# A mixture-of-experts stage: the next tile's token choice placed beside this tile's experts, and the scatter's transposes one batch ahead

**Profiler page.** How to read it: one execution, slowest core, us unless ns; L and a number is a source line. 1 busy time by engine, 2 the same in 40 slices (tenths; PEclk the granted TensorE clock), 3 DMA queues, 4 the chain that set the end, 5 groups by cost and what they waited for, 6 DMA issues and landing times. The chain is left out here.

```text
span 8149.9 us, 166818 instructions
## 1 busy us (share of the span) xinstructions
PE 6748.2 (83%) x67266; PEld 4385.1 (54%) x67266; DVE 5223.7 (64%) x9523; ACT 3678.6 (45%) x5957; POOL 1673.9 (21%) x1711
## 2 busy tenths in 40 slices
PE   6747669888878999989987999994788488877998
PEld 4526436666654666655554666662344255544766
DVE  4543378888837777742226777773788566657677
ACT  3422336666554666652223666664221244442222
POOL 2200011111121222210002222220444222211222
PEclk6757669899988999999987999996999688888999
DMA  4520011011014444430013444440000277740000
GB/s 139 162 57 0 16 27 22 20 29 28 21 29 104 109 107 102 104 92 5 0 26 86 110 106 103 105 102 12 0 1 1 56 146 146 141 94 9 7 7 12
DMA packets 597801, 496.98 MB, mean 61 GB/s; under 512 B 260894, under 2 KB 491094, under 8 KB 595318
## 3 DMA queue, kind: packets, MB, share of 16 engines
q1 hardware_dynamic: 588682, 482.32, 25.4%
q10 hardware_dynamic: 8400, 4.58, 0.2%
HBM read 420.96 MB, written 65.32 MB: 60 GB/s over the span
## 5 line engine op out<-in xcount | busy, mean ns | idle before, releaser
L3121 DVE TENSOR_REDUCE L_xattn_mx<-L_xattn_pm 128x1 f32<-128x386 f32 (+2 forms) x4096 | 2098.2, 571 | 662.1 <-PE L_xattn_pm L2985 659.5
L3091 ACT ACTIVATE L_xattn_E<-L_xattn_sc 128x800 f32<-128x800 f32 (+2 forms) x1664 | 1329.4, 837 | 885.2 <-PE L_xattn_sc L3028 694.1
L2985 PE MATMUL L_xattn_pm<-L_xattn_k,L_xattn_qb 128*128 128x386 bf16 (+2 forms) x4096 | 1231.9, 354 | 208.7 <-issue 130.9
L3028 PE MATMUL L_xattn_sc<-L_xattn_QS,L_xattn_KS 128*128 128x200 bf16 (+4 forms) x9728 | 1077.8, 241 | 47.2 <-ACT L_xattn_E L3091 46.0
L3028 PEld LDWEIGHTS L_xattn_sc<-L_xattn_QS,L_xattn_KS 128*128 128x128 bf16 (+2 forms) x9728 | 709.4, 101 | 419.0 <-issue 217.4
L3013 PE MATMUL L_xattn_po<-L_xattn_E,L_xattn_v 128*9 128x100 f32 (+4 forms) x32768 | 927.0, 254 | 0.4 <-ACT L_xattn_E L3091 0.3
L3013 PEld LDWEIGHTS L_xattn_po<-L_xattn_E,L_xattn_v 128*9 128x9 f32 (+4 forms) x32768 | 670.6, 93 | 224.8 <-issue 167.8
L2985 PEld LDWEIGHTS L_xattn_pm<-L_xattn_k,L_xattn_qb 128*128 128x128 bf16 (+1 forms) x4096 | 397.7, 105 | 570.4 <-DVE L_xattn_mx L3121 312.7
L3091 ACT ACTIVATE L_xattn_E<-L_xattn_sc,L_xattn_biasT 128x800 f32<-128x800 f32 (+1 forms) x384 | 353.8, 926 | 380.0 <-PE L_xattn_sc L3028 376.7
L2935 POOL COPY L_xattn_v<-L_xattn_kv 128x1408 f32<-128x1408 f32 x96 | 130.5, 1360 | 1900.6 <-PE L_xattn_po L3013 1900.4
L299 DVE TENSOR_TENSOR l1f_h<-l1f_sg,l1f_u 128x400 f32<-128x400 f32 x256 | 145.6, 571 | 392.1 <-PE l1f_u L274 351.8
(11 more groups left out here) (611 smaller groups left out, 12134.0 us busy)
## 6 DMA issues: line engine op xcount, KB each, us to landing
L_xattn_KS<-kparts SPq DMA_DIRECT2D x576, 361.0 KB
L_xattn_kv<-in_ctx_dram SPq DMA_DIRECT2D x96, 704.0 KB
kparts<-l0a_part SPq DMA_DIRECT2D x32, 1083.0 KB, 5.4
L_xattn_k<-kparts SPq DMA_DIRECT2D x96, 361.0 KB
l0a_kc<-in_ctx_dram SPq DMA_DIRECT2D x32, 704.0 KB
L_xattn_QS<-L_xattn_qparts SPq DMA_DIRECT2D x768, 12.5 KB
L_xattn_KS<-L_xattn_ownparts SPq DMA_DIRECT2D x384, 25.0 KB
l1a_kdram<-l1a_kd SPq DMA_DIRECT2D x64, 117.2 KB
```

Of the source, the lines that this page charges most:

```text
L2985: nc.tensor.matmul(pm[bank][0:r, 0:width], qb16[p][:, w * WQ:w * WQ + r], k16[p][:, 0 if own else w // (H // 2), cols], start=True, stop=T ...
L3028: ins = nc.tensor.matmul(sc[n % 2][0:r, at:at + GC], KS[p][:, g, first[j]:first[j] + r], QSw[p][:, g * GC:(g + 1) * GC], start=True, stop= ...
L3091: nc.scalar.activation(E[n % NE][0:r, :].rearrange("s (e w) -> s e w", e=2), src, ACT.Exp, bias=0.0 if own else biasT[0:r, j, bass.ds(b, 1 ...
L3121: nc.vector.reduce_max(mx[p][0:r, w, c:c + 1], pm[bank][0:r, 0:min(KW, KEYS - c * KW)], AX).then_inc(z["emptied"], 1)
```

**Timings so far.**

| | before |
|---|---|
| three runs, us | 8134.72, 8149.32, 8157.13 (median 8149.32) |
| profiled execution, us | 8152.1 (span 8149.9) |
| this stage in the span, us | 624 to 932, four tiles of about 77 |
| engines busy over the whole span | TensorE 83%, VectorE 64%, ScalarE 45%, GpSimd 21% |
| engines busy in the second tile (700.6 to 778), us | TensorE 58.74, VectorE 20.84, ScalarE 19.41 |
| table loads of ScalarE in a tile | 2, of 1.28 us each |

**Task.**

```python
def _L0_ffn_ref(hidden_states, gate_w, Wg, Wu, Wd, Ws_g, Ws_u, Ws_d):
    b, s, d = hidden_states.shape            # 32, 100, 128
    e = gate_w.shape[0]                      # 16
    cap = int(s * F_C / e)                   # 12
    logits = jnp.einsum('bsd,ed->bse', hidden_states, gate_w)
    scores = jax.nn.softmax(logits, axis=-1).transpose(0, 2, 1)
    topk_w, topk_idx = jax.lax.top_k(scores, cap)
    x_tok = jnp.take_along_axis(hidden_states[:, None, :, :], topk_idx[..., None], axis=2)
    g = jnp.einsum('becd,efd->becf', x_tok, Wg)
    u = jnp.einsum('becd,efd->becf', x_tok, Wu)
    h = jax.nn.gelu(g, approximate=False) * u
    eo = jnp.einsum('becf,edf->becd', h, Wd) * topk_w[..., None]
    ...
    flat = flat.at[flat_idx].add(eo.reshape(-1, d))
    out = flat.reshape(b, s, d)
    gs = jnp.einsum('bsd,fd->bsf', hidden_states, Ws_g)
    us = jnp.einsum('bsd,fd->bsf', hidden_states, Ws_u)
    shared = jnp.einsum('bsf,df->bsd', jax.nn.gelu(gs, approximate=False) * us, Ws_d)
    return out + shared
...
x = _layernorm(x + _L0_ffn_ref(x, ...))
```

**Change tried.** The tile's buffers `xs`, `xg` and `ohw` become pairs. The loop over tiles is written out. The choice of tile i + 1 is cut into pieces (`front`) that each engine executes after the matching step of the experts of tile i; the first tile's choice is executed alone, as a tile -1 without experts. In the scatter, TensorE issues the transposes of batch b + 1 (`back`) before the matmuls of batch b (`scatter`). The bodies of `expert`, `down` and `take` are those of before with the tile's index and further waits across tiles. The scatter of a tile starts after the next tile's gather, since both use `pt`.

```diff
-        xs, xtm = s.sb("xs", [D, TT]), s.sb("xtm", [L, BT, D])
+        xs, xtm = [s.sb(f"xs{p}", [D, TT]) for p in range(2)], s.sb("xtm", [L, BT, D])
...
-        oh, ohw = s.sb("oh", [L, BT, E, CAP]), s.sb("ohw", [L, BT, E, CAP])
+        oh, ohw = s.sb("oh", [L, BT, E, CAP]), [s.sb(f"ohw{p}", [L, BT, E, CAP]) for p in range(2)]
...
-        xg, eog = s.sb("xg", [D, E, BT, CAP]), s.sb("eog", [D, BT, E * CAP])
+        xg, eog = [s.sb(f"xg{p}", [D, E, BT, CAP]) for p in range(2)], s.sb("eog", [D, BT, E * CAP])
...
-        def moving(n):
-            return xg[:, n].rearrange("d b c -> d (b c)") if n < E else xs[:, (n - E) * (TT // 2):(n - E + 1) * (TT // 2)]
+        has = lambda i: 0 <= i < NT
+        TILES = range(-1, NT)
+        two = lambda n, at: range(2 * (n - at), 2 * (n - at) + 2) if at <= n < at + BT // 2 else ()
+        def moving(i, n):
+            return xg[i % 2][:, n].rearrange("d b c -> d (b c)") if n < E else xs[i % 2][:, (n - E) * (TT // 2):(n - E + 1) * (TT // 2)]
...
-            with pe.Fori(0, NT) as i:
+            def front(i, k_):
+                for b in two(k_, 0):
+                    if b == 0:
+                        pe.wait_ge(q["staged"], i + 1)
+                        if i >= 2:
+                            pe.wait_ge(q["scopied"], (i - 1) * BT)
                     if b >= 2:
+                        pe.wait_ge(q["tcopied"], i * BT + b - 1)
+                    nc.tensor.transpose(pt[b % 2][0:L, 0:D], xs[i % 2][:, b * L:(b + 1) * L], k["ident"][:]).then_inc(q["turned"], 1)
+                if k_ == 4:
+                    pe.wait_ge(q["tcopied"], i * BT + BT)
+                    for b in range(BT):
+                        ins = nc.tensor.matmul(pt[0][0:L, b * E:(b + 1) * E], xs[i % 2][:, b * L:(b + 1) * L], gT[:], start=True, stop=True)
+                    ins.then_inc(q["scored"], 1)
+                if k_ == 8:
+                    pe.wait_ge(q["weighted"], i + 1)
+                    nc.tensor.transpose(pt[1][:, 0:L], sco[:].rearrange("t b e -> t (b e)"), k["ident"][0:L, 0:L]).then_inc(q["rowed"], 1)
+                if k_ == 11:
+                    pe.wait_ge(q["posed"], i + 1)
+                    nc.tensor.transpose(pt[0][0:L, 0:128], pos[:], k["ident"][:]).then_inc(q["posturned"], 1)
+                for b in two(k_, 14):
+                    if b == 0:
+                        pe.wait_ge(q["hot"], i + 1)
                     if b >= 2:
+                        pe.wait_ge(q["gcopied"], i * BT + b - 1)
                     nc.tensor.matmul(pt[b % 2][:, 0:E * CAP], xtm[:, b, :], oh[:, b].rearrange("t e c -> t (e c)"),
                                      start=True, stop=True).then_inc(q["gathered"], 1)
+            def down(i, n):
+                e, w = steps[n]
+                pe.wait_ge(q["multiplied"], i * NS + n + 1)
+                if n >= 2:
+                    pe.wait_ge(q["ecopied"], i * E + min(n - 1, E))
+                elif i:
+                    pe.wait_ge(q["added"], i)
...
+            def expert(i, n):
+                e, w = steps[n]
+                if n == 0:
+                    pe.wait_ge(q["gcopied"], (i + 1) * BT)
...
+            def back(i, b):
+                n = i * BT + b
+                if b == 0:
+                    pe.wait_ge(q["hotw"], i + 1)
+                    pe.wait_ge(q["ecopied"], (i + 1) * E)
+                    if has(i + 1):
+                        pe.wait_ge(q["gcopied"], (i + 2) * BT)
+                if b >= 2:
+                    pe.wait_ge(q["scopied"], n - 1)
+                for h in range(2):
+                    nc.tensor.transpose(pt[b % 2][0:HS, h * D:(h + 1) * D], eog[:, b, h * HS:(h + 1) * HS], k["ident"][:])
+                for h in range(2):
+                    ins = nc.tensor.transpose(pt[b % 2][0:HS, 2 * D + h * L:2 * D + (h + 1) * L],
+                                              ohw[i % 2][:, b, h * EH:(h + 1) * EH].rearrange("t e c -> t (e c)"), k["ident"][0:L, 0:L])
+                ins.then_inc(q["slotted"], 1)
+            def scatter(i, b):
+                n = i * BT + b
+                pe.wait_ge(q["scopied"], n + 1)
+                dst = pa[b // (BT // 2)][:, b % (BT // 2) * L:(b % (BT // 2) + 1) * L]
+                for h in range(2):
+                    ins = nc.tensor.matmul(dst, eoS[b % 2][:, h, :], owS[b % 2][:, h, :], start=False, stop=(h == 1), skip_group_check=True)
+                ins.then_inc(q["scattered"], 1)
+            for i in TILES:
+                for n in range(NS):
+                    if has(i):
+                        expert(i, n)
+                    if has(i + 1):
+                        front(i + 1, n)
+                if has(i):
+                    down(i, E)
+                    down(i, E + 1)
+                    for b in range(BT + 1):
+                        if b < BT:
+                            back(i, b)
+                        if b:
+                            scatter(i, b - 1)
...
+            def front(i, k_):
+                for b in two(k_, 0):
+                    if b == 0 and i:
+                        act.wait_ge(q["gathered"], i * BT)
+                    act.wait_ge(q["turned"], i * BT + b + 1)
                     nc.scalar.activation(xtm[:, b, :], pt[b % 2][0:L, 0:D], ACT.Copy).then_inc(q["tcopied"], 1)
+                if k_ == 6:
+                    act.wait_ge(q["smaxed"], i + 1)
+                    nc.scalar.activation(sco[:], sco[:], ACT.Exp).then_inc(q["exped"], 1)
+                for b in two(k_, 14):
+                    act.wait_ge(q["gathered"], i * BT + b + 1)
+                    if b == 0 and i >= 2:
+                        act.wait_ge(q["downed"], (i - 1) * NS)
+                    nc.scalar.activation(xg[i % 2][:, :, b, :], pt[b % 2][:, 0:E * CAP].rearrange("d (e c) -> d e c", c=CAP),
                                          ACT.Copy).then_inc(q["gcopied"], 1)
...
+            def front(i, k_):
+                if k_ == 0:
+                    if i >= 2:
+                        dve.wait_ge(q["added"], i - 1)
+                    nc.vector.tensor_copy(xs[i % 2][:], xT[:, i * TT:(i + 1) * TT]).then_inc(q["staged"], 1)
+                if k_ == 5:
+                    dve.wait_ge(q["scored"], i + 1)
+                    link(nc.vector.tensor_reduce(st[:, 0, :], logit, AX, ALU.max))
+                    nc.vector.tensor_tensor(sco[:], logit, bc(0), ALU.subtract).then_inc(q["smaxed"], 1)
+                if k_ == 7:
+                    dve.wait_ge(q["exped"], i + 1)
+                    link(nc.vector.tensor_reduce(st[:, 1, :], sco[:], AX, ALU.add))
+                    link(nc.vector.reciprocal(st[:, 2, :], st[:, 1, :]))
+                    nc.vector.tensor_tensor(sco[:], sco[:], bc(2), ALU.mult).then_inc(q["weighted"], 1)
+                if k_ == 9:
+                    dve.wait_ge(q["rowed"], i + 1)
+                    link(nc.vector.tensor_copy(row[:, 0:L], pt[1][:, 0:L]))
+                    dve.sem_inc(held, 1)
+                    link(nc.vector.max(m8[:], row[:]))
+                    dve.sem_inc(held, 1)
+                    link(nc.vector.match_replace(rep[:], m8[:], row[:], -1.0))
+                    dve.sem_inc(held, 1)
+                    link(nc.vector.max(m8[:], rep[:]))
+                    link(nc.vector.tensor_copy(m8b[:, 0:CAP - 8], m8[:, 0:CAP - 8]))
+                if k_ == 10:
+                    dve.sem_inc(held, 1)
+                    link(nc.vector.match_replace(rep2[:], m8b[:], rep[:], -1.0))
+                    link(nc.vector.tensor_scalar(rep2[:, 0:L], rep2[:, 0:L], -1.0, None, ALU.is_equal))
+                    link(nc.vector.tensor_tensor_scan(pos[:], one[:], rep2[:, 0:L], 0.0, ALU.mult, ALU.add))
+                    nc.vector.tensor_tensor(pos[:], pos[:], rep2[:, 0:L], ALU.mult).then_inc(q["posed"], 1)
+                if k_ == 12:
+                    dve.wait_ge(q["posturned"], i + 1)
+                    link(nc.vector.tensor_copy(posT[:].rearrange("t b e -> t (b e)"), pt[0][0:L, 0:128]))
+                    if i:
+                        dve.wait_ge(q["gathered"], i * BT)
+                if k_ in (12, 13):
+                    for b in range((k_ - 12) * BT // 2, (k_ - 11) * BT // 2):
+                        ins = nc.vector.tensor_tensor(oh[:, b], posT[:, b, :].unsqueeze(2).to_broadcast([L, E, CAP]), slot[:], ALU.is_equal)
+                    if k_ == 13:
+                        ins.then_inc(q["hot"], 1)
+                for b in two(k_, 14):
+                    if b == 0:
+                        dve.wait_ge(q["hot"], i + 1)
+                        if i >= 2:
+                            dve.wait_ge(q["slotted"], (i - 1) * BT)
+                    ins = nc.vector.tensor_tensor(ohw[i % 2][:, b], oh[:, b], sco[:, b, :].unsqueeze(2).to_broadcast([L, E, CAP]), ALU.mult)
+                    if b == BT - 1:
+                        ins.then_inc(q["hotw"], 1)
+            def take(i, n):
+                dve.wait_ge(q["downed"], i * NS + n + 1)
```

(177 more changed lines are left out.)

**Predicted.** The prediction took the first feed-forward's four tiles of about 77 us, with the choice's chain and TensorE's scatter waits, as the limit. Three middle tiles save 51 us, the last about 5; 56, taken as 53, gives 8096 us, range 8072 to 8121.

**After the run.** New time over old: 0.9871, so faster.

The kernel after takes 8045.03 us (median of 4 runs, 8037.2 to 8052.54) against 8153.23 us (8134.72 to 8159.68): ratio 0.9871, 95% interval 0.9858 to 0.9883, 108 us or 1.3% faster. The forecast was faster by 53 us with 8072 as the lower end; the sign was right and the size half of what came.

What follows compares the result with a forecast made beforehand.

Steps and rivals of the forecast that it cites:

- what moves off the path: First feed-forward: for three of four tiles the 22.1 us choice leaves the end-setting chain; the first tile's has nothing to hide behind.
- the experts at full clock: Experts of a tile: about 31.5 us instead of 34.4, as the 6.5 us stretch at clock 0.53 roughly halves.
- the cost of the choice beside the experts: Added to TensorE among the experts: about 6.2 us of choice work at full clock, plus 7 us for hand-overs.
- hand-overs: Beside the experts: an estimated 7 us for the staging copy, ScalarE's two table loads and VectorE's top-k chain.
- the scatter's sum: Scatter: 1.41 us of TensorE work per batch, eight batches about 12.5 us with the ends, against 20.4.
- the allowance of 3 us for a falling clock in the scatter: Per tile: 3 us added because the clock may still fall in the scatter, as before (0.64).
- the forecast of 60 us per tile: Middle tile: 31.5 + 6.2 + 7 + 12.5 + 3 = 60 us instead of 77.
- the last tile: Last tile of the first feed-forward: no choice beside its experts, gains about 5 us in its scatter.
- The way to a slower kernel: Hand-overs keep half clock beside the experts: 80 to about 90 us per tile, 8190 us; slower by over 0.3%, chance 0.03.
- the unrolled loop: Loop over tiles written out: the summed saving of some 56 us was taken as 53.

**Why the prediction had the sign right and the size wrong.**

The main cause: a middle tile of the first feed-forward went from 77.5 to 50.2 us, in about equal parts because the token choice moved beside the experts (choice and experts 57.1 us in a row, 42.3 together) and because the scatter's transposes were issued one batch ahead (scatter, addition and turn 20.4 us, now 7.9). Made alone, the first part saved 45.6 us of the stage and the second 42.1, of 94.6 for both. TensorE's clock is inside both parts: with the old order and only useless matmuls in TensorE's waits the stage was 35.1 us shorter. In the scatter the clock alone brought 18.8 us to 14.4, and the transposes issued ahead brought 14.4 to 7.9.

- **Right: what moves off the path.** Three of four choices were to leave the path and the first was to stay. The first still takes 21.8 us alone, and the three others left it.
- **Right: the experts at full clock.** The estimate was 31.5 us; the last tile's experts, with no choice beside them, take 31.5 at clock 1.00, against 35.0 at 0.91 in the second tile before.
- **Nearly right: the cost of the choice beside the experts.** Forecast were 6.2 us of TensorE's work and 7 us of hand-overs, 13.2 in all. Measured are 42.3 - 31.5 = 10.8. From each row of the choice to the start of the next on TensorE it is about 5.3 us of work; the other 5.5 are waits and one stretch at half clock, shown here in the timeline of the kernel after:

```profile
695.27 0.42 PE L1075 MATMUL l0f_pt<-ident,l0f_xs 128*100 128x128 f32 x2 [1.07 <-DVE l0f_xs L1228]
...
709.11 0.69 PE L1103 MATMUL l0f_pa<-l0f_hh,l0f_wdT 128*128 128x96 f32 x4 [1.17 <-DVE l0f_hh L1290]
...
711.86 1.06 PE L1103 MATMUL l0f_pa<-l0f_hh,l0f_wdT 128*128 128x96 f32 x4
...
714.42 1.06 PE L1103 MATMUL l0f_pa<-l0f_hh,l0f_wdT 128*128 128x96 f32 x4
```

  An expert's step, 1.34 us at full clock, takes 2.56 from 711.86 to 714.42. The wait of 1.17 us ahead of it goes back to ScalarE, which loads a table on either side of the softmax's exponential, 1.28 us each:

```profile
705.41 1.28 ACT L1175 ACT_TABLE_LOAD   x1
706.71 0.31 ACT L1175 ACTIVATE l0f_sco<-l0f_sco 100x128 f32<-100x128 f32 x1
707.04 1.28 ACT L1192 ACT_TABLE_LOAD   x1
```

  With a plain copy in place of the exponential, and so without these loads, that wait is gone and the stage was 5.5 us shorter in the one run made. A stretch at half clock remained, earlier in the tile; why it stands where it does is not shown.

- **Wrong: the scatter's sum, the term that was mis-sized.** It added the durations of a batch's three groups of matmuls, 0.69 + 0.38 + 0.34 = 1.41 us, and came to 12.5 us for eight batches with the ends. A batch takes 0.88 us on average (742.83 - 736.66, seven batches apart) and the scatter 7.9. The rows of the kernel before held most of the answer in their starts: 760.87, 761.40 and 761.62 are 0.53 and 0.22 us apart. Where useless matmuls fill the waits of the old order, the row behind the last transposes starts 0.17 us after them (751.85 to 752.02): 0.92 us in all. The Trainium skill, "Trainium Kernel Development and Optimization", section Performance Expectations, warns that matmul busy time is a bad measure of how close a kernel is to roofline, because matmuls are pipelined. The trace agrees that they are: 1.41 us by durations against 0.88 from start to start.
- **Wrong: the allowance of 3 us for a falling clock in the scatter.** With the choice moved beside the experts and the scatter left in its old order, the scatter with its waits of 0.69 us per batch still ran at 0.62 in the second tile, and at 0.64 in the last tile, which has no choice beside it. With the waits filled or covered it ran at 1.00. The change that removed the waits also removed the reason for the allowance. With the 4.6 us too much in the scatter's sum this makes 7.6 of the 9.8 us by which the forecast of 60 us per tile was above the measured 50.2; the rest is the cost of the choice, 13.2 against 10.8. The Trainium skill, "TensorE: Matmul & The Clock Gate", section What's actually happening, says that TensorE's clock is throttled until activity releases it; the 0.62 and the 1.00 of the same matmuls agree.
- **Wrong: the last tile.** It was given 5 us, for the scatter alone. Its experts, scatter and addition took 54.8 us before (931.86 - 877.06) and take 40.6 after (832.92 - 792.28), 14 us less. Some 11 of these are the scatter's, by the two terms above; the other 3 are its experts', which now begin at full clock behind a dense scatter. With the scatter left in its old order they began at half clock and took 33.9 us instead of 31.5.
- **The way to a slower kernel, half clock all through the experts, did not come.** The second tile's experts ran at 0.92 with the choice beside them.

Three tiles that save 27 instead of 17 us and a last one that saves 14 instead of 5 make the 39 us between the forecast sum's saving of 56 and the stage's 94.6. The forecast took 3 us off its sum for the unrolled loop; some 13 of the kernel's 108 us lie outside the stage, within the spread of the runs, and are not explained.

**What to carry to other kernels.**

For work whose rows overlap on TensorE, take the cost of a piece from the distance between starts of neighbouring rows, not from the sum of durations; here that alone would have put the scatter at about 8 us instead of 12.5. Where a stretch shows a granted clock near half, removing its waits can gain twice, the wait and the slow matmuls beside it: here 6.5 and 4.4 us of a scatter of 18.8. The stretch that follows can start faster too, here by 2.4 us in the last tile's experts. An allowance against a cost should be dropped where the change removes what causes that cost.

**What the runs showed of the hardware that was not expected.**

Useless matmuls made the kernel faster: with TensorE's waits filled and nothing else changed, the kernel took 8101.43 us instead of 8145.72 (ratio 0.9948, 0.9931 to 0.9964). Short regular waits were enough to lose the clock: 0.69 us in each batch of 1.78 us brought the scatter to half clock at its third batch, while 0.25 us in the same 1.78 us left it at 1.00 through all eight.
